# Attention, channel mix and two norms on one core: the first norm moves into attention and the channel mix starts two steps earlier

**Trace summary.** The page is one execution under the profiler, slowest core; times in us unless marked ns, Lnnn a source line. Parts: engine busy times, 40 slices in busy tenths (PEclk is TensorE's granted clock), DMA queues, the critical chain, the costliest instruction groups (busy, mean ns, idle before and its releaser), DMA issues.

```text
span 382.4 us, 8336 instructions
## 1 busy us (share of the span) xinstructions
PE 319.5 (84%) x2832; PEld 183.7 (48%) x2832; DVE 322.1 (84%) x582; ACT 233.1 (61%) x432; POOL 164.5 (43%) x288
## 2 busy tenths in 40 slices
PE   5968757989999999999999999999999884877700
PEld 2534334644556455455555555555555433555500
DVE  2887679888999999999999999999999425699974
ACT  2332310657777677677687687777768764755533
POOL 8654430333353333433443344334433430567633
PEclk9999985599999999999999999999999998899965
DMA  4499982122423422332333323332240100000007
GB/s 149 165 259 351 341 303 68 29 70 70 121 73 77 108 61 63 102 93 59 87 90 82 87 65 78 85 89 65 78 101 18 31 2 1 1 2 0 0 2 219
DMA packets 25848, 35.79 MB, mean 94 GB/s; under 512 B 5328, under 2 KB 15312, under 8 KB 25808
## 3 DMA queue, kind: packets, MB, share of 16 engines
q1 hardware_dynamic: 25808, 35.28, 32.7%
HBM read 22.15 MB, written 12.58 MB: 91 GB/s over the span
## 4 chain that ended last, share of the span: by engine, by line
PE 40%; DVE 28%; SPq 10%; issue 9%; DMA 4%; ACT 4%; POOL 2%; DVEq 1%; POOLq 0%; ACTq 0%
DVE nmax L644 15%; PE ps_av L420 12%; PE single L382 10%; PE pair L348 7%; SPq L225 3%; PE single L446 3%; SPq L226 3%; DVE nmax_t L673 2%; PE pair L335 2%; DMA sin<-in_rope_sin 2%; DVE stats L699 2%; PE pair L300 1%; PE single L429 1%; DMA xt<-in_x_t 1%; SPq L234 1%
## 5 line engine op out<-in xcount | busy, mean ns | idle before, releaser
L545 ACT ACTIVATE probs<-single 128x512 f32<-128x512 f32 x320 | 172.3, 598 | 70.9 <-PE single L382 69.9
L644 DVE TENSOR_REDUCE nmax<-pair 128x8 f32<-128x1024 f32 (+2 forms) x160 | 188.2, 1211 | 11.5 <-PE pair L335 11.4
L891 POOL TENSOR_SCALAR_AFFINE_SELECT probs<-probs 128x512 f32<-128x512 f32 x128 | 79.7, 634 | 141.0 <-ACT probs L545 140.9
L382 PE MATMUL single<-qa,ka 64*128 64x384 f32 (+3 forms) x512 | 88.2, 374 | 4.8 <-DMA qa<-nmax_t 2.4
L420 PE MATMUL ps_av<-probs,vs 128*32 128x512 f32 (+3 forms) x1024 | 89.1, 444 | 0.1
L348 PE MATMUL pair<-ka,qa 62*128 62x512 f32 (+3 forms) x512 | 73.8, 354 | 12.2 <-DVE nmax L644 9.9
L382 PEld LDWEIGHTS single<-qa,ka 64*128 64x128 f32 x512 | 48.2, 191 | 68.8 <-ACT probs L545 59.3
L348 PEld LDWEIGHTS pair<-ka,qa 62*128 62x128 f32 x512 | 47.4, 197 | 19.7 <-DVE nmax L644 13.2
L335 PE MATMUL pair<-of_key,of_query 64*128 64x256 bf16 (+1 forms) x320 | 45.8, 271 | 0.0
L300 PE MATMUL pair<-xt,wqk_t 128*128 128x512 f32 x64 | 33.0, 664 | 11.5 <-DMA xt<-in_x_t 11.4
L861 POOL TENSOR_TENSOR rot<-rot_a,rot_b 128x512 f32<-128x512 f32 x16 | 22.8, 1430 | 19.7 <-DVE rot_b L640 13.7
(11 more groups left out here) (71 smaller groups left out, 293.7 us busy)
## 6 DMA issues: line engine op xcount, KB each, us to landing
ka<-k_rows SPq DMA_DIRECT2D x128, 64.0 KB, 2.6
qa<-q_rows SPq DMA_DIRECT2D x128, 64.0 KB, 2.7
q_rows<-split SPq DMA_DIRECT2D x8, 512.0 KB, 4.1
k_rows<-split SPq DMA_DIRECT2D x8, 512.0 KB, 4.2
xt<-in_x_t SPq DMA_DIRECT2D x8, 256.0 KB, 5.1
k_rows<-split SPq DMA_DIRECT2D x8, 256.0 KB, 4.4
z_all<-in_x SPq DMA_DIRECT2D x8, 256.0 KB, 3.0
out<-z_all SPq DMA_DIRECT2D x4, 512.0 KB, 4.1
```

What stands on the lines that cost most here:

```text
L382: return pe.matmul(bank_of("p2", n, t)[:, at:at + T - 128 * j], ka[rows, cc, tok + 128 * j:tok + 128 * j + 128], qa[rows, cc, tok + 128 * ...
L545: act.activation(probs[:, n % 2, t, :], bank_of("p2", n, t)[:, :], ACT.Exp, scale=SCALE).then_inc(S["exp_done"], 1)
L644: return dve.tensor_reduce(dst, src, AX.X, ALU.max, negate=True)
L891: pool.affine_select(out=view, in_=view, compare_op=ALU.is_ge, fill=0.0, base=0, pattern=[[0, view.shape[1]], [1, 128]], channel_multiplie ...
```

**Timings so far.**

| | before |
|---|---|
| median of 3 runs | 382.9 us (381.93 to 383.82) |
| the profiled execution's own time | 384.15 us |
| span of its trace | 382.4 us |
| PE busy | 319.5 us (84%) |
| DVE busy | 322.1 us (84%) |
| ACT busy | 233.1 us (61%) |
| POOL busy | 164.5 us (43%) |

**Computes.**

```python
qkv = einsum('bti,oi->bto', x, W_qkv)            # q, k, v: 16 heads of 8; rotary embedding on q and k
attn = softmax(where(causal, q @ k.T / sqrt(8), -inf))
x = layernorm(x + einsum('bti,oi->bto', attn @ v, W_out))        # first norm
x_prev = x moved on by one token, zeros first
xr = mu_r * x + (1 - mu_r) * x_prev
xk = mu_k * x + (1 - mu_k) * x_prev
r = sigmoid(xr @ W_r.T)
k = square(relu(xk @ W_k.T))
x = layernorm(x + r * (k @ W_v.T))                               # second norm
```

**Change tried.** The channel mix becomes part of the loop over steps, which runs on to step 42. Turn n of the mix starts in step 30 + n, so turns 0 and 1 lie in attention's last two steps. A turn's transposes and mixed inputs are in its own step, the matmuls of k and r one step later, the matmul of v and the gate's product two steps later, statistics and second norm three, outputs five steps after the last batch of a group in `TOGETHER`.

The first norm's small sums go from DVE to POOL, in four stages, one per attention step for batches 0 to 5. The root and the reciprocal become a power of -0.5 on POOL. The norm's tiles of 128 tokens go from DVE to ACT, one per step for batches 0 to 5, in place in `z_all`, so that POOL's copy goes. The gate uses tanh, with half of W_v: sigmoid(r) = (1 + tanh(r/2)) / 2. k squared goes from POOL to DVE. `scaled` is read from PSUM. `x1_t`, k, v and r of the mix have one PSUM bank each, where two turns had two. The second norm's sums go to POOL, and its tiles are shared between DVE and ACT. There are five stores in place of four.

```diff
-STEP = ("B1", "max", "p0", "av0", "p2", "B0", "av1", "p4", "A1", "turn", "C", "p6", "project", "unit",
-        "av3", "av2", "p8", "A0")
+STEP = ("B1", "x1t", "max", "p0", "av0", "p2", "B0", "fk", "av1", "p4", "A1", "fv", "turn", "C", "p6", "fr", "project",
+        "unit", "av3", "av2", "p8", "A0")
+MIX = NN - 2
+LAST = NN + 11
+TOGETHER = ((0, 1), (2, 3), (4, 5), (6,), (7,))
...
+def norm_step(bb, stage):
+    return NG * bb + 7 + (stage if bb < B - 2 else 0)
+def normal_step(bb, j):
+    return NG * bb + 11 + j if bb < B - 2 else NN + 3 + bb - (B - 2)
...
+        ps_x1t, ps_k, ps_fv, ps_r = ps_qk
...
         # PE
+            def mix_transposes(n):
+                if n == 0:
+                    pe.wait_ge(S["pair_free"], len(FIRST) * NN)
+                pe.wait_ge(S["x1_ready"], NB * (n + 1))
+                after(pe, S["scaled"], 2 * n)
+                for j in range(NB):
+                    mm = pe.transpose(ps_x1t[:, 128 * j:128 * j + 128], z_all[:, n * NB + j, :], ident[:, :])
+                mm.then_inc(S["x1_ps"], 1)
...
         # ACT
+            def mix_scaled(n, a, name):
+                after(act, S[name], n)
+                act.activation(scaled[:, a, :], ps_x1t, ACT.Copy, scale=mu[:, a:a + 1]).then_inc(S["scaled"], 1)
...
+            def mix_gate(n):
+                act.wait_ge(S["r_ps"], n + 1)
+                after(act, S["gated_done"], n - 1)
+                act.activation(gate[:, n % 2, :], ps_r, ACT.Tanh, scale=0.5).then_inc(S["gate_ready"], 1)
...
+            def first_normalise(bb, j):
+                act.wait_ge(S["x1_shift"], bb + 1)
+                normalise(bb * NB + j).then_inc(S["x1_ready"], 1)
...
+            for s in range(0, LAST):
+                scored, turn = s < NN, s - MIX
...
                 if scored:
-                    exps(s, 0, 6)
+                    exps(s, 0, 2)
+                if 0 <= turn < B:
+                    mix_copy(turn)
+                    mix_scaled(turn, 1, "mix_k")
+                if scored:
+                    exps(s, 2, 4)
+                if 0 <= turn - 1 < B:
+                    mix_relu(turn - 1)
+                if scored:
+                    exps(s, 4, 6)
+                if 0 <= turn < B:
+                    mix_scaled(turn, 0, "mix_r")
                 if batch_of(s) is not None:
                     batch_out(batch_of(s))
                 if scored:
                     exps(s, 6, 8)
+                if 0 <= turn - 1 < B:
+                    mix_gate(turn - 1)
                 if s >= 2 and s % 2 == 0 and (s - 2) // 2 < NU:
                     unit_out((s - 2) // 2)
                 if scored:
                     exps(s, 8, 10)
+                for bb in range(B):
+                    for j in range(NB):
+                        if normal_step(bb, j) == s:
+                            first_normalise(bb, j)
...
         # DVE
+            def mix_square(n):
+                dve.wait_ge(S["relu_done"], n + 1)
+                after(dve, S["fv_ps"], n - 1)
+                dve.tensor_tensor(k_sq[:, n % 2, :], k_relu[:, n % 2, :], k_relu[:, n % 2, :], ALU.mult
+                                  ).then_inc(S["sq_done"], 1)
+            def mix_gated(n):
+                dve.wait_ge(S["fv_ps"], n + 1)
+                dve.wait_ge(S["gate_ready"], n + 1)
+                after(dve, S["z2_ready"], n - 1)
+                dve.scalar_tensor_tensor(out=gated[:, n % 2, :], in0=gate[:, n % 2, :], scalar=1.0, in1=ps_fv,
+                                         op0=ALU.add, op1=ALU.mult).then_inc(S["gated_done"], 1)
...
+                    elif what == "fk":
+                        if 0 <= turn - 1 < B:
+                            mix_square(turn - 1)
+                        if 0 <= turn < B:
+                            mix_input(turn, 1, "mix_k", 1)
+                    elif what == "fv":
+                        if 0 <= turn - 2 < B:
+                            mix_gated(turn - 2)
+                            if turn - 2 == B - 1:
+                                last_sum(turn - 2)
+                                mix_stats(turn - 2)
+                    elif what == "fr":
+                        if 0 <= turn < B:
+                            mix_input(turn, 0, "mix_r", 2)
...
         # POOL
+            def moments(lo, hi, stage):
+                at = slice(lo * NB, hi * NB)
+                m_even, q_even, m_odd, q_odd = (stats[:, at, a] for a in (1, 2, 4, 5))
+                h, v = half[:, at], var[:, at]
+                if stage == 0:
+                    link(pool.tensor_tensor(h, m_even, m_odd, ALU.subtract))
+                    link(pool.tensor_scalar(h, h, 0.5, None, ALU.mult))
+                    pool.tensor_tensor(v, q_even, q_odd, ALU.add)
+                    link(pool.tensor_tensor(mean[:, at], h, m_odd, ALU.add))
+                elif stage == 1:
+                    pool.tensor_tensor(h, h, h, ALU.mult)
+                    link(pool.tensor_scalar(v, v, 1.0 / D, EPS, ALU.mult, ALU.add))
+                    link(pool.tensor_tensor(v, v, h, ALU.add))
+                elif stage == 2:
+                    link(pool.tensor_tensor(rstd[:, at], v, power[:, at], ALU.pow))
+                else:
+                    link(pool.tensor_tensor(h, mean[:, at], rstd[:, at], ALU.mult))
+                    return pool.tensor_scalar(shift[:, at], h, -1.0, None, ALU.mult)
...
+            def mix_sum(n):
+                wait(S["gated_done"], n + 1)
+                z = z_all[:, n * NB:n * NB + NB, :].rearrange("p i d -> p (i d)")
+                pool.tensor_tensor(z, gated[:, n % 2, :], z, ALU.add).then_inc(S["z2_ready"], 1)
+            def second_norm(i):
+                lo, hi = TOGETHER[i][0], TOGETHER[i][-1] + 1
+                wait(S["z2_stats"], NB * hi)
+                for stage in range(4):
+                    last = moments(lo, hi, stage)
+                last.then_inc(S["norm_ready"], 1)
...
                     keep_causal(probs[:, n % 2, 0:4, 0:128])
+                for bb in range(B):
+                    for stage in range(4):
+                        if norm_step(bb, stage) == s:
+                            first_norm(bb, stage)
```

More of the change, by code:

```diff
@@ L37, in batch_of, with dve_tiles @@
 def batch_of(s):
-    return (s - 6) // NG if s >= 6 and s % NG == 2 else None
+    return (s - 6) // NG if s >= 6 and s % NG == 2 and (s - 6) // NG < B else None
+def dve_tiles(bb):
+    return 1 if bb < B - 2 else 2
+def norm_step(bb, stage):
+    return NG * bb + 7 + (stage if bb < B - 2 else 0)
+def normal_step(bb, j):
+    return NG * bb + 11 + j if bb < B - 2 else NN + 3 + bb - (B - 2)
 def single_uses():
@@ L98, in attention_block @@
         var = sb("var", [128, B * NB])
[L99 removed]
+        power = sb("power", [128, B * NB])
         shift = sb("shift", [128, B * NB])
@@ L136, in attention_block @@
         ps_v = [single[0], single[1]]
-        ps_k, ps_r = [pair[s][:, 0:512] for s in range(2)], [pair[s][:, 512:1024] for s in range(2)]
+        ps_x1t, ps_k, ps_fv, ps_r = ps_qk
         S = {n: sem(n) for n in (
@@ L279, in _ @@
                     late(s)
-            with sp.Fori(0, B // 2) as i:
+            for i, together in enumerate(TOGETHER):
+                n0, n1 = together[0], together[-1] + 1
                 sp.wait_ge(S["out_ready"], i + 1)
                 sp.wait_ge(S["out_ready_act"], i + 1)
-                sp.wait_ge(S["out_ready_pool"], i + 1)
-                sp.dma_start(out_rows[i], z_all[:, bass.ds(2 * i * NB, 2 * NB), :]).then_inc(S["stored"], 16)
-            sp.wait_ge(S["stored"], 16 * (B // 2))
+                sp.dma_start(out[n0:n1].rearrange("b (i p) d -> p (b i) d", p=128),
+                             z_all[:, n0 * NB:n1 * NB, :]).then_inc(S["stored"], 16)
+            sp.wait_ge(S["stored"], 16 * len(TOGETHER))
         @block.tensor
@@ L448, in batch_projection, with mix_k, mix_r, mix_v @@
                 mm.then_inc(S["sum_ps"], 1)
-            for s in range(-2, NN + 3):
+            def mix_transposes(n):
[6 more added lines that the diff above has]
+                mm.then_inc(S["x1_ps"], 1)
+            def mix_k(n):
+                if n == 0:
+                    pe.wait_ge(S["ffn_in"], 16)
+                pe.wait_ge(S["mix_k"], n + 1)
+                after(pe, S["relu_done"], n)
+                pe.matmul(ps_k, ffn_t[:, 1, :], mixed[:, n % 2, 1, :], start=True, stop=True).then_inc(S["fk_ps"], 1)
+            def mix_r(n):
+                pe.wait_ge(S["mix_r"], n + 1)
+                after(pe, S["gate_ready"], n)
+                for j in range(NB):
+                    mm = pe.matmul(ps_r[:, 128 * j:128 * j + 128], mixed[:, n % 2, 0, 128 * j:128 * j + 128],
+                                   ffn_t[:, 0, :], start=True, stop=True)
+                mm.then_inc(S["r_ps"], 1)
+            def mix_v(n):
+                if n == 0:
+                    pe.wait_ge(S["wv_ready"], 1)
+                pe.wait_ge(S["sq_done"], n + 1)
+                after(pe, S["gated_done"], n)
```

(167 more changed lines are left out.)

108 lines of the change are left out of this document (12 added, 96 removed).

**Forecast.** Attention, with PE and DVE nearly gapless, was to end at 318 us; then a mix paced by PE, with DVE about level, adds 39 us (357) and the end 9 us: 366 us, between 358 and 375.

**Outcome.** The edit saved 1.3% of the run time.

| | before | after |
|---|---|---|
| median | 383.36 us (381.93 to 384.14, 4 runs) | 378.44 us (377.7 to 378.82, 4 runs) |
| ratio to before | | 0.9874, 95% interval 0.9838 to 0.9909 |
| span of the trace | 382.4 us | 376.4 us |
| the profiled execution's own time | 384.15 us | 378.15 us |

What follows compares the result with a forecast made beforehand.

Steps and rivals of the forecast that it cites:

- a danger to its exponentials and masks: Some 30 attention steps: ACT's tile and POOL's chained operations delay each by 0.7 us, about 387 us; chance of slower 0.03.
- Attention ends at 318 us, two turns being done by then: Attention's end: from 312 us, 4 us later for turns 0 and 1, perhaps 2 us more for ACT's tiles and POOL's stages.
- The early start saves time: Attention's last two steps: turns 0 and 1 bring about 5 us of PE work there, with about 1.5 us free.
- 39 us for the mix at 80% density: Channel mix after attention: PE has about 31 us of work, at 80% density against 71% before, so ends at 357 us.
- 9 us for the end, only the last batch being left: After the mix: last batch's gate product, sum, statistics, norm, tiles and store take 9 us in place of 16.9.
- DVE falls level with PE: Channel mix: without the first norm's tiles but with k squared, DVE falls from 36.58 to about 30 us busy.
- the 0.9 us or so of the estimate: k squared on DVE in the channel mix: an estimated 7 us for eight batches, by POOL's 1.04 us.
- The sum was one of spans: Whole kernel: attention to 318 us, mix to 357 us, end to 366 us.

**Why the prediction was wrong.**

The direction was right: the time fell, by 1.3%. The size was wrong: 366 us were forecast, 378.44 measured.

**The main cause: the second norm's small operations on POOL (sums, variance, a power and a shift, ten for a group of one or two batches), for which the forecast had no price in the channel mix and at the end, lengthened these two stages by 6.0 and 6.3 us.** That is about the 12 us by which the forecast missed. The profiled run lies 12.15 us above it: 4.4 us in the mix (43.43 us, 39 forecast), 6.6 us at the end (15.55 us, 9 forecast), 1.75 us between a trace's span and a run's own time, less 0.6 us as attention ended earlier than forecast. With these operations left out, and POOL doing one small operation per group in place of ten, the mix took 37.40 us, the end 9.27 us and the kernel 364.1 us (14 us less by the medians, 12.2 us by the traces), close to the forecast. With the turns also started two steps later, leaving them out brought 11.4 us by the medians and 12.0 by the traces.

The forecast counted POOL's small operations only as a load on attention's steps, and as a danger to its exponentials and masks. But each operation takes about 0.20 us, and the next dependent one starts some 0.15 us later; the power takes 1.04 us for four values per partition and 1.67 us or more for eight. The ten of a norm are about 4.0 us for one batch and 4.9 to 6.3 us for two. Before the change DVE had the same arithmetic in operations of 0.18 us, with the root on ACT: in the chain of waits of before, the second norm of two batches began at 368.65 us, and the first tile that used it came at 370.86.

Step by step:

- *Attention ends at 318 us, two turns being done by then.* The changed kernel's last exponential ended at 317.42 us, but the terms were off. The early start lengthened attention by 6.8 us (252.64 us against 245.86 with the turns started two steps later), not by 4. The norm tiles on ACT and POOL's stages cost it about 0.3 us (245.86 against 245.58 before), not 2. The sum came out by luck, because the first exponential lay 2.7 us earlier than in the profiled run of before (64.78 against 67.49 us). All seven traces with the change have it at 64.6 to 65.3 us, but there is one trace of before, and no run here explains the difference.
- *The early start saves time.* It doesn't. As the kernel stands, starting the turns two steps later took 375.01 us, about 3 us less than 378.44; with the second norm's sums left out, it took 363.61 against 364.1 us. The steps that empty attention cover the first two turns just as well: batch 2's transposes started at 316.24 us with the early start and at 316.66 us without. In the traces the early start lengthened attention by 6.2 to 6.8 us and shortened the mix by 3.6 to 3.7. It also puts the second norm of batches 0 and 1 ahead of the first norm of batch 7 in POOL's queue; how much of the 3 us that order makes stays open.
- *39 us for the mix at 80% density.* This term failed for want of POOL's chains. Up to 336.4 us PE was 89% busy (16.98 of 19 us), better than assumed. Then batch 3's residual sum stood on POOL behind two chains, DVE's statistics waited 7.47 us, and once more 3.88 us at batch 5. The mix took 43.43 us, 37.40 with the sums left out, and 37.62 with only the residual sum moved to DVE. PE's granted clock was also down to 0.73 and 0.71 in the two windows from 336.4 to 363.2 us, where eight small matmuls took 1.92 us in place of 1.05 after PE had idled. The first such pause, 2.22 us for ACT's norm tiles of batch 6, is there with the sums left out too; the runs don't price the clock by itself.
- *9 us for the end, only the last batch being left.* This term failed for the same reason. The end took 15.55 us, because not one batch but three groups of the second norm follow each other on POOL behind the last statistics. With the sums left out it took 9.27 us.
- *DVE falls level with PE.* It fell below it: 27.36 us busy in the mix against PE's 32.92 us. k squared took DVE 0.69 us each, less than the 0.9 us or so of the estimate.
- The sum was one of spans; a run's own time is 1.75 us more in both profiled runs (384.15 against 382.4 us, 378.15 against 376.4 us). The prediction left that out.

Leaving the operations out is not the same as placing them better, and no run got the whole 12 to 14 us back with them in the kernel. With seven of the ten operations moved to DVE the kernel took 370.54 us, with the residual sum moved to DVE 370.99 us, and with both 370.06 us. The traces say why the gains don't add up. With the residual sum moved, the mix took 37.62 us and the end 14.71: most of the gain is in the middle. With the seven operations moved they took 39.30 and 12.65 us: much of the gain is the same waits in the middle. With both they took 38.62 and 12.54 us, and the end is still 3.3 us longer than with the sums left out. There three groups of the second norm still follow each other, with their powers on POOL. In the middle, the first norm of batch 7 still ran on POOL until 343.62 us and held batch 7's transposes until 345.35 us, as late as in the changed kernel. What moving this norm or the powers as well would bring wasn't tried.

**What to carry to other kernels.**

Price a chain of small dependent operations by its number of operations, each with its gap, on the engine that gets it, and then ask what else stands behind it in that engine's queue: here 4 to 6 us of tiny work held up a sum of 1.3 to 1.65 us for which DVE, and behind it PE and ACT, had to wait. Moving that one sum to DVE took the mix from 43.43 to 37.62 us, with every chain still on POOL. Work that is started earlier saves time only if the place that it leaves would not have been filled anyway. And when a gain is forecast from two engines' busy times, price the end of the kernel operation by operation, because little overlaps there: in the 13.2 us after the last statistics DVE worked for 1.81 us, ACT for 4.17 and POOL for 7.02.

**What the runs showed of the hardware.**

A POOL operation on four or eight values per partition, the power aside, takes 0.19 to 0.24 us alone, and up to 0.78 us while DVE works. Timelines of POOL and then of DVE in the changed kernel:

```profile
350.08 0.78 POOL L873 TENSOR_TENSOR var<-stats 128x8 f32<-128x8 f32 x1
350.82 0.70 POOL L874 TENSOR_TENSOR mean<-half,stats 128x8 f32<-128x8 f32 x1
351.66 0.20 POOL L876 TENSOR_TENSOR half<-half 128x8 f32<-128x8 f32 x1
```

```profile
350.12 0.67 DVE L745 TENSOR_TENSOR k_sq<-k_relu 128x512 f32<-128x512 f32 x1
350.71 0.74 DVE L738 SCALAR_TENSOR_TENSOR mixed<-x_t,mu_rest,scaled 128x512 f32<-128x512 f32 x1
351.37 0.68 DVE L752 SCALAR_TENSOR_TENSOR gated<-gate,pair 128x512 f32<-128x512 f32 x1
```

The two slow ones end just after DVE's square and DVE's mixed input end, which read two operands each from SBUF. The one of 0.20 us ran during the gate's product, which has an operand in PSUM. The Trainium skill, page "GPSIMD Engine Reference", section "Specifications", says that GpSimd shares its SBUF interfaces with VectorE and contends with VectorE instructions that have two SBUF inputs. These six lines agree with it: 0.78 and 0.70 us beside two SBUF inputs, 0.20 us beside one. The delay goes the other way too. With seven of the second norm's operations moved to DVE, one of these took 1.27 us in place of 0.17, and ended as POOL's residual sum ended. POOL and then DVE in that run:

```profile
343.06 1.68 POOL L927 TENSOR_TENSOR z_all<-gated,z_all 128x512 f32<-128x512 f32 x1 [2.90 <-DVE gated L752]
```

```profile
343.49 1.27 DVE L782 TENSOR_TENSOR half<-stats 128x8 f32<-128x8 f32 x1
```

So the change, which put k squared on DVE and the small sums on POOL, made operations meet that delay each other. The ten operations of batch 7's first norm took 4.0 us in the changed kernel, where DVE stood waiting, and 5.6 us with both moves to DVE, where it worked. How much of the kernel's time this is wasn't measured.
